# Key weights multiplied into both layers of a learned update, and four products as crossed 64x64 sets, in the first stage of a token tower

## The diff under test

Three new 128x128 weights are made once, ahead of the turns: `WK0 = Wk Ws0`, `WK1 = Wk Ws1` and `WKV = Wk - Wv`. With x the normalized token, the first layer's input is then `x WK0`, the second's is `x WK1 + s0 Ws1`, accumulated in one bank, and preds minus values is `x WKV + s0 + s1`. Neither `keys` nor `x1` is formed. The four products of x (rate, z0, the first part of z1, KV) are each made for both chunks at once by `crossed`: four 64x64 matmuls, each on one half of the rows and one half of the columns of the array. The second chunk comes out with its two images exchanged between the partition halves, and the gradient products of that chunk pair them again. x is evicted to a tile of its own, `xn`, and copied to `X` later by ScalarE. As x1 isn't there, the second layer's gradient is summed in two parts, from s0 (`g_1`) and from x (`g_2`, a third slot), and the second part is multiplied by Wk at the end, as the first layer's is. GpSimd's two sums fall away; `dd + s1` is VectorE's. The order of the steps is written out with the number of fills behind each; what is left of the 16 fills comes at the end of a turn.

```diff
...
-        wkq = sb("wkq", [128, 7, 128])
-        WK, WV, WA, W0, W1, W1T, WQ = range(7)
+        wkq = sb("wkq", [128, 11, 128])
...
-                        tail_copy("Tx1", x1T, 0, "x1T", "g1")
+                        tail_copy("Ts0", s0T, 0, "s0T", "g1")
...
-                            act.copy(X[:, bass.ds(it, 1), c, :], Bk[c][1][:, :]).then_inc(s["X"], 1)
-                        for c in range(2):
-                            act.wait_ge(s["K"], k.n[c])
-                            act.wait_ge(s["z0"], k.old)
-                            act.wait_ge(s["x1"], k.old)
-                            act.copy(keys[:, c, :], Bk[c][0][:, :]).then_inc(s["keys"], 1)
+                            act.wait_ge(s["KV"], k.old)
+                            act.wait_ge(s["kept"], k.old)
+                            act.copy(xn[:, c, :], Bk[c][1][:, :]).then_inc(s["X"], 1)
+                        for c in range(2):
+                            act.wait_ge(s["A"], k.n[c])
+                            act.wait_ge(s["D"], k.old)
+                            act.activation(tha[:, c, :], Bk[c][1][:, :], ACT.Tanh, bias=hbias[:, 2:3], scale=0.5).then_inc(s["tha"], 1)
                         for c in range(2):
                             act.wait_ge(s["z0"], k.n[c])
                             act.wait_ge(s["q0"], k.old)
+                            act.activation(s0[:, c, :], Bk[c][0][:, :], ACT.Silu, bias=bias[:, 0:1]).then_inc(s["s0"], 1)
+                        for c in range(2):
                             act.wait_ge(s["Z0"], k.old)
-                            act.activation(s0[:, c, :], Bk[c][1][:, :], ACT.Silu, bias=bias[:, 0:1])
-                            act.activation(q0[:, c, :], Bk[c][1][:, :], ACT.Tanh, bias=hbias[:, 0:1], scale=0.5).then_inc(s["a0"], 1)
+                            act.activation(q0[:, c, :], Bk[c][0][:, :], ACT.Tanh, bias=hbias[:, 0:1], scale=0.5).then_inc(s["a0"], 1)
                         for c in range(2):
                             act.wait_ge(s["z1"], k.n[c])
-                            act.wait_ge(s["d"], k.old)
+                            act.wait_ge(s["q1"], k.old)
+                            act.activation(s1[:, c, :], Bk[c][1][:, :], ACT.Silu, bias=bias[:, 1:2]).then_inc(s["s1"], 1)
                             act.wait_ge(s["Z1"], k.old)
-                            act.activation(s1[:, c, :], Bk[c][0][:, :], ACT.Silu, bias=bias[:, 1:2])
-                            act.activation(q1[:, c, :], Bk[c][0][:, :], ACT.Tanh, bias=hbias[:, 1:2], scale=0.5).then_inc(s["a1"], 1)
-                        for c in range(2):
-                            act.wait_ge(s["A"], k.n[c])
-                            act.wait_ge(s["D"], k.old)
-                            act.activation(tha[:, c, :], Bk[c][0][:, :], ACT.Tanh, bias=hbias[:, 2:3], scale=0.5).then_inc(s["tha"], 1)
+                            act.activation(q1[:, c, :], Bk[c][1][:, :], ACT.Tanh, bias=hbias[:, 1:2], scale=0.5).then_inc(s["a1"], 1)
+                        for c in range(2):
+                            act.wait_ge(s["X"], k.n[c])
+                            act.copy(X[:, bass.ds(it, 1), c, :], xn[:, c, :]).then_inc(s["kept"], 1)
...
+                dve.tensor_copy(wkq[:, WKT, :], MB[:, 128:256]).then_inc(w_set, 1)
+                dve.tensor_tensor(wkq[:, WKV, :], wkq[:, WK, :], wkq[:, WV, :], ALU.subtract).then_inc(w_set, 1)
+                dve.wait_ge(t_ps, 2)
+                dve.tensor_copy(wkq[:, WK0:WK0 + 2, :], MB[:, 256:512].rearrange("p (l n) -> p l n", l=2)).then_inc(w_set, 1)
...
-                        dve.tensor_tensor(grads[:, :, :], grads[:, :, :], GB[:, 0:2, :], ALU.add).then_inc(s["gacc"], 1)
+                        dve.tensor_tensor(grads[:, :, :], grads[:, :, :], GB[:, 0:3, :], ALU.add).then_inc(s["gacc"], 1)
...
-                    def slopes(sl, th, ready, p, q):
-                        for c in range(2):
-                            dve.wait_ge(s[ready], n[c])
-                            dve.scalar_tensor_tensor(th[:, c, :], sl[:, c, :], -1.0, th[:, c, :], ALU.add, ALU.mult).then_inc(s[p], 1)
-                        for c in range(2):
-                            dve.wait_ge(s[p], n[c])
-                            dve.scalar_tensor_tensor(th[:, c, :], sl[:, c, :], 1.0, th[:, c, :], ALU.add, ALU.subtract).then_inc(s[q], 1)
-
-                    slopes(s0, q0, "a0", "p0", "q0")
+                    def slope(c, sl, th, ready, p, q):
+                        dve.wait_ge(s[ready], n[c])
+                        dve.scalar_tensor_tensor(th[:, c, :], sl[:, c, :], -1.0, th[:, c, :], ALU.add, ALU.mult).then_inc(s[p], 1)
+                        dve.wait_ge(s[p], n[c])
+                        dve.scalar_tensor_tensor(th[:, c, :], sl[:, c, :], 1.0, th[:, c, :], ALU.add, ALU.subtract).then_inc(s[q], 1)
+
                     for c in range(2):
-                        dve.wait_ge(s["V"], n[c])
-                        dve.wait_ge(s["x1"], n[c])
+                        dve.wait_ge(s["KV"], n[c])
+                        dve.wait_ge(s["s0"], n[c])
                         dve.wait_ge(s["E"], old)
-                        dve.tensor_tensor(dd[:, c, :], x1[:, c, :], Bk[c][1][:, :], ALU.subtract).then_inc(s["d1"], 1)
-                    slopes(s1, q1, "a1", "p1", "q1")
+                        dve.tensor_tensor(dd[:, c, :], s0[:, c, :], Bk[c][0][:, :], ALU.add).then_inc(s["d1"], 1)
                     for c in range(2):
+                        dve.wait_ge(s["s1"], n[c])
+                        dve.wait_ge(s["d1"], n[c])
+                        dve.tensor_tensor(dd[:, c, :], dd[:, c, :], s1[:, c, :], ALU.add).then_inc(s["d"], 1)
                         dve.wait_ge(s["tha"], n[c])
                         dve.wait_ge(s["d"], n[c])
                         dve.scalar_tensor_tensor(dd[:, c, :], tha[:, c, :], 1.0, dd[:, c, :], ALU.add, ALU.mult).then_inc(s["D"], 1)
-                    for c in range(2):
+                        slope(c, s1, q1, "a1", "p1", "q1")
                         dve.wait_ge(s["D"], n[c])
                         dve.wait_ge(s["q1"], n[c])
                         dve.wait_ge(s["TZ1"], old)
                         dve.scalar_tensor_tensor(Z1[:, c, :], q1[:, c, :], 1.0, dd[:, c, :], ALU.mult, ALU.mult,
                                                  accum_out=zsum[:, 0, bass.ds(it * 2 + c, 1)]).then_inc(s["Z1"], 1)
                     for c in range(2):
+                        slope(c, s0, q0, "a0", "p0", "q0")
+                    for c in range(2):
                         dve.wait_ge(s["dx"], n[c])
                         dve.wait_ge(s["TZ0"], old)
                         dve.tensor_tensor(Z0[:, c, :], dd[:, c, :], Bk[c][1][:, :], ALU.add).then_inc(s["E"], 1)
-                    for c in range(2):
                         dve.wait_ge(s["E"], n[c])
                         dve.scalar_tensor_tensor(Z0[:, c, :], q0[:, c, :], 1.0, Z0[:, c, :], ALU.mult, ALU.mult,
                                                  accum_out=zsum[:, 1, bass.ds(it * 2 + c, 1)]).then_inc(s["Z0"], 1)
...
-                        pe.transpose(MB[:, 0:128], wkq[:, W1, :], ident).then_inc(t_ps, 1)
-                pe.wait_ge(w_set, 2)
+                        pe.transpose(MB[:, 0:128], wkq[:, W1, :], ident)
+                        pe.transpose(MB[:, 128:256], wkq[:, WK, :], ident).then_inc(t_ps, 1)
+                pe.wait_ge(w_set, 4)
+                pe.matmul(MB[:, 256:512], wkq[:, WKT, :], wkq[:, W0:W0 + 2, :].rearrange("p l n -> p (l n)"),
+                          start=True, stop=True).then_inc(t_ps, 1)
+                pe.wait_ge(w_set, 5)
...
-                    def mm(c, bank, w, mov):
-                        return pe.matmul(Bk[c][bank][:, :], wkq[:, w, :], mov, start=True, stop=True)
-
-                    def xk(c):
-                        return X[:, bass.ds(it, 1), c, :].rearrange("p a n -> p (a n)")
-
+                    def mm(c, bank, w, mov, start=True):
+                        return pe.matmul(Bk[c][bank][:, :], wkq[:, w, :], mov, start=start, stop=True)
 
                     def t_h(c):
                         pe.wait_ge(s["hT"], n[c])
-                        pe.wait_ge(s["tha"], old)
+                        pe.wait_ge(s["d1"], old)
...
-                    def k_(c):
-                        pe.wait_ge(s["X"], n[c])
-                        pe.wait_ge(s["Hs"], n[c])
-                        pe.wait_ge(s["x1T"], old)
-                        mm(c, 0, WK, xk(c)).then_inc(s["K"], 1)
+                    def crossed(bank, w, name, stop=True):
+
+                        for g in range(G):
+                            rows = slice(g * D, (g + 1) * D)
+                            for c in range(2):
+                                to = g if c == 0 else G - 1 - g
+                                last = pe.matmul(Bk[c][bank][to * D:(to + 1) * D, :], wkq[rows, w, rows],
+                                                 xn[rows, c, :], start=True, stop=stop)
```

(157 more changed lines are left out.)

## What the kernel has to compute

```python
xf = jnp.fft.rfft(patches, axis=-2, norm='ortho')
h = concatenate([x_real, x_imag], axis=-1) @ W.T            # (16, 1024, 64): B = 16 images, 1024 tokens
x = _layernorm(h)
keys, values = x @ Wk, x @ Wv                               # 64 x 64 weights
alr = (sigmoid(x @ Wlr + blr) * MAX_ALR).reshape(-1)
def _lmm(Ws, bs, x):
    for i in range(2):
        x = x + silu(x @ Ws[i] + bs[i])
    return x
loss = sum(mean((_lmm(Ws, bs, keys) - values) ** 2, -1) * alr)
gWs, gbs = grad(loss)(Ws, bs)                               # over all 16384 tokens
nWs, nbs = adamw_step(Ws, gWs), adamw_step(bs, gbs)
h = h + _lmm(nWs, nbs, x @ Wq)
h = h + experts(_layernorm(h))                              # top 2 of 16
```

## Where the time went without the edit

| | |
|---|---|
| median of 3 runs | 978.74 us (978.1 to 980.46) |
| the profiled execution's own time | 980.8 us |
| its span | 979.0 us |
| TensorE busy | 709.8 us (73%) |
| VectorE, ScalarE, GpSimd busy | 456.6, 312.0, 478.7 us |
| GpSimd's `x1` sum, 128x512 f32 | 16 times, 1615 ns each |
| mean granted TensorE clock | 0.874 of full speed |
| first stage | to about 330 us of the span |

### Profiler output for the unedited kernel

How to read it: one execution, slowest core, us unless ns; L and a number is a source line. 1 busy time by engine, 2 the same in 40 slices (tenths; PEclk the granted TensorE clock), 3 DMA queues, 4 the chain that set the end, 5 groups by cost and what they waited for, 6 DMA issues and landing times. The chain is left out here.

```text
span 979.0 us, 15302 instructions
## 1 busy us (share of the span) xinstructions
PE 709.8 (73%) x4034; PEld 461.5 (47%) x4035; DVE 456.6 (47%) x1022; ACT 312.0 (32%) x547; POOL 478.7 (49%) x467
## 2 busy tenths in 40 slices
PE   3799999999996698788753066777673477777660
PEld 3224424434433365455432055666663367676560
DVE  1245745754765458888887223323232132223230
ACT  0134444444344233333331033333331243333320
POOL 2020121121122005776776727777777277777774
PEclk9999999999998798988985578888988697878985
DMA  9985956966800481222121145555542333333320
GB/s 187 195 157 98 183 106 118 171 120 119 147 0 1 77 172 46 71 74 72 69 70 66 62 117 154 161 147 157 157 139 93 100 86 101 102 106 98 98 72 6
DMA packets 118113, 104.63 MB, mean 107 GB/s; under 512 B 27470, under 2 KB 111893, under 8 KB 118088
## 3 DMA queue, kind: packets, MB, share of 16 engines
q1 hardware_dynamic: 99400, 74.10, 36.9%
q0 software_dynamic: 17888, 30.06, 9.0%
q10 hardware_dynamic: 800, 0.16, 0.1%
HBM read 70.81 MB, written 35.58 MB: 109 GB/s over the span
## 5 line engine op out<-in xcount | busy, mean ns | idle before, releaser
L691 POOL DMA_INDIRECT routed_rows<-rows x128 | 136.8, 1068 | 92.8 <-issue 83.7
L1165 POOL DMA_INDIRECT out_dram<-cx x144 | 144.0, 1000 | 59.5 <-issue 41.5
L1161 POOL DMA_INDIRECT routed_rows<-cx x144 | 142.6, 991 | 62.2 <-issue 39.6
L1258 PE MATMUL ct<-cst,cx 128*128 128x128 f32 x288 | 51.4, 306 | 130.1 <-DMA cx<-routed_rows 129.9
L451 PE MATMUL tok<-xb,M 128*64 128x512 f32 x512 | 130.9, 621 | 12.8 <-DMA xb<-in_x_dram 12.8
L271 POOL TENSOR_TENSOR x<-keys,s 128x512 f32<-128x512 f32 x16 | 25.8, 1615 | 219.2 <-ACT q L331 219.2
L1211 DVE TENSOR_TENSOR chid<-cgl,ch 128x512 f32<-128x512 f32 x72 | 49.5, 687 | 161.2 <-ACT cgl L1183 161.2
L1233 PE MATMUL cyp<-w3s,chT 128*128 x576 | 96.7, 320 | 9.5 <-issue 5.6
L1258 PEld LDWEIGHTS ct<-cst,cx 128*128 128x128 f32 x288 | 34.0, 152 | 142.5 <-DMA cx<-routed_rows 142.4
L1233 PEld LDWEIGHTS cyp<-w3s,chT 128*128 128x128 f32 x576 | 82.6, 221 | 24.1 <-issue 24.0
L1203 DVE TENSOR_TENSOR cwy<-cyp,cx 128x256 f32<-128x256 f32 x72 | 30.6, 424 | 133.8 <-PE cyp L1233 133.7
(11 more groups left out here) (199 smaller groups left out, 1144.2 us busy)
## 6 DMA issues: line engine op xcount, KB each, us to landing
cx<-routed_rows SPq DMA_DIRECT2D x288, 98.5 KB
xb<-in_x_dram SPq DMA_DIRECT2D x32, 576.0 KB, 9.5
xb<-in_x_dram SPq DMA_DIRECT2D x32, 512.0 KB, 7.9
routed_rows<-pad SPq DMA_DIRECT2D x2, 1674.5 KB, 18.4
routed_rows<-cx POOLq DMA_INDIRECT x144
out_dram<-cx POOLq DMA_INDIRECT x144
xb<-in_x_dram SPq DMA_DIRECT2D x32, 64.0 KB, 7.6
w<-in_L_ffn_w_dram SPq DMA_DIRECT2D x4, 512.0 KB, 9.7
```

What stands on the lines that cost most here:

```text
L691: pool.indirect_dma_start(out=xs[0], out_offset=bass.IndirectOffsetOnAxis(ap=rows[r][:, t, SLOT:SLOT + 1].bitcast(U32), axis=0), in_=rows[ ...
L1161: pool.indirect_dma_start(out=xs[1], out_offset=bass.IndirectOffsetOnAxis(ap=xt[j][:, t, NEXT:NEXT + 1].bitcast(U32), axis=0), in_=xt[j][: ...
L1165: pool.indirect_dma_start(out=out_rows, out_offset=bass.IndirectOffsetOnAxis(ap=xt[j][:, t, ID:ID + 1].bitcast(U32), axis=0), in_=xt[j][:, ...
L1258: mm = pe.transpose(T1B[:, t * 128:(t + 1) * 128], xt[nxt.j][:, t, 0:2 * D], ident)
```

## A guess before measuring

TensorE was taken as the limit in the first stage's eight turns. Inner turns +14 us, first turn -2, last -6 made +6 us, the clock's chance and fewer matmul changes cancelling: 985 us, range 967 to 1000.

## Timing with the edit

Run time went up by 1.7%.

The changed kernel takes 995.62 us (median; 994.43 to 998.88), the kernel before in the same comparison 978.42 us: a ratio of 1.0172, 95% interval [1.0145, 1.0199], so 17.2 us slower. The profiled execution has a span of 993.1 us (before 979.0).

What follows compares the result with a forecast made beforehand.

Steps and rivals of the forecast that it cites:

- Inner turns, the work saved: First stage, each turn: four crossed sets save 3.4 us of TensorE, the third gradient set costs 1.2 us, 2.2 us net.
- fewer changes between kinds of matmul: First stage: saves 1 us a turn, taken to cancel the clock's half chance of another 12 us.
- The strongest reason against it: Crossed sets: quarters run one row half after the other, nothing of the 3.4 us is saved, time near 1000 us.
- Inner turns, the waits: Six inner turns: 3 us of waiting in each, some 1.5 us more at the second chunk's way back.
- the other term: Inner turns: some 1.5 us more where the second chunk's way back waits for VectorE's longer serial chain.
- The clock: Inner turns: clock falls to half after waiting without fills, 2 us a turn in about half of the cases.
- The first turn and the new weights: First stage: the first turn gives back 2 us; the new weights and the wider fold cost under 1 us.
- The last turn: Latency between x and the way back: gives back 6 us, as keys, their eviction and a GpSimd sum leave.

## Review

### Why the prediction had the direction right and the size too small

The forecast was 985 us (+0.7%), with 967 to 1000 as the range; the kernel took 995.6 us against 978.4 (+1.7%). The main cause of the loss is the place of the fills, the independent token products that fill TensorE's waits. A turn is the work on one pair of images; at its start TensorE does the gradient's tail of the pair before, and waits for the new token x. The new order has no fill between the start of a turn and the copy of x out of PSUM, so TensorE is idle for 3.0 us there in each inner turn, and its clock then falls to half. With three of the 16 fills moved into that stretch, and nothing else altered, the changed kernel took 970.8 us: 24.8 us less, and 7.6 us less than the kernel before.

- *Inner turns, the work saved.* Forecast: four crossed sets (four 64x64 products on the quarters of the array, in place of two full ones) save 3.4 us of TensorE and the third gradient set costs 1.2, so 2.2 us less per turn, and fewer changes between kinds of matmul give 1 us more. Measured: 34.3 us of work before, 31.7 after at full clock, so 2.6 us less. A product had been priced at 0.85 us; two in a row took 1.98. At 0.9 to 1.0 us each the sum of sets and gradient alone is 2.4 to 2.8 us, so no gain from fewer changes is seen. The quarters run at once: a set took 1.09 us, two full products 1.98. The strongest reason against it, one row half after the other, didn't occur; it was put near 1000 us, but by the forecast's own numbers it gives 985 + 6 x 3.4, some 1005 us, outside the range. The Trainium skill, TensorEngine Tiling (Array Packing), Available Configurations, has the array as four tiles in 64x64 mode; the trace agrees: a set of four took 1.09 us.
- *Inner turns, the waits.* Forecast: 3 us ahead of the token's transposes and 1.5 us elsewhere. Measured: 3.04 us, and idle time in a turn rose by 3.8 us in all (4.7 against 0.9), so 0.7 us elsewhere. The main wait held, the other term was twice too large. The wait was read off the one turn of the kernel before that had no fills, which showed 2.3 us of wait there.
- *The clock.* Forecast: 2 us a turn in half of the cases. The 6 us that this makes in six turns were set against 6 us for fewer changes between kinds of matmul, so that the sum of +6 us held nothing for the clock. This step failed. The clock fell in every turn of the changed kernel, and the gain set against it wasn't there. With three products of constants, read by nobody, in the empty stretch the changed kernel took 983.0 us, 12.6 us less, with the token no earlier; 9.1 us of it were in the six inner turns. The row that decided it had been read: in the last turn of the kernel before, behind nearly the same tail work, two products took 3.35 us instead of 1.98. With a longer wait forecast than the 2.3 us ahead of that row, the clock should have been counted nearly in full.
- *The first turn and the new weights.* Forecast 2 us less for the turn, and under 1 us for the new weights and the wider fold. Measured: the turn is 3.6 us shorter but starts 2.2 us later, so it ends 1.4 us earlier. Of the later start 1.2 us are the product of the new weights and the wait for its copy. What the wider fold costs wasn't measured.
- *The last turn.* Forecast: 6 us less, as keys, their eviction and a GpSimd sum leave a chain that is latency alone between x and the way back (the product that carries the second layer's gradient to the first). This step failed, by 8 us: the turn took 42.3 us instead of 40.5. The forecast piece was there, 5.6 us between x and the way back. But the sum stopped at that point. Behind it, the way back waits for a VectorE chain that goes chunk by chunk, and the first layer's slopes stand ahead of the next sum: 4.1 us more. The tail with its third gradient set, partly at half clock, takes 2.8 us more, the stretch ahead of x 0.6. With the slopes put back ahead of the difference of predictions and values this turn took 2.4 us less (39.9 us), 2.2 us of it in the stretch behind the way back. So about half of the 4.1 us is the place of the slopes; the rest stayed, with the second chunk's wait of 1.54 us for VectorE's chain. How the tail's 2.8 us divide between the third set and the clock wasn't measured.

The sum again, by what was measured: 17.1 us in six inner turns (3.8 us more idle and 2.6 us less work in each makes 7.2 us, clock 9.1, and 0.7 us because the first of them is longer than the others: it was so with fills or constants in the stretch too, and not with the first layer's slopes put back), 1.4 us back by the end of the first turn, 1.8 more in the last: 17.5 us, against 17.2 between the medians. That they agree so closely is in part luck, as the time behind the first stage varied by 5.8 us between the profiles.

Set beside the forecast of +14, -2 and -6 us, most of the miss is the last turn's (7.8 us). The inner turns are off by 3 us only because errors cancel: the clock's 9.1 us weren't in the sum, but 4 us of the waiting and 2.4 us of work, over the six turns, fell away against it.

GpSimd's two sums, which the change removes, gave nothing in the inner turns: there TensorE had waited for none of them. In the last turn it had waited 2.8 us for the first of the two, which is part of the 5.6 us won there.

The counter-test: the kernel before, with the six fills that stood in its tail and around the token's transposes moved to the end of the turn and no other change, took 1002.4 us, 24 us more. So a loss of this size needs none of the new arithmetic, which saves about 2.6 us of TensorE's work a turn; the order hid that.

### What to carry to other kernels

When work is taken off a nearly full TensorE, look first at which stretch of the turn the remaining independent work covers: three fills at the end of the turn cost 24.8 us more than the same three ahead of the awaited token. Price an empty stretch twice, for the wait and for the slower clock behind it. And follow a latency chain to the end of the stage before booking its gain: 5.6 us won between x and the way back were lost again, 4.1 us ahead of the last turn's tail and 2.8 us in it.

### What the runs showed of the hardware

- The clock fell after the wait, while TensorE was working again. Windows of the changed kernel around it (the token's transposes start at 239.60; the columns are those above, clock third from the end):

```profile
238.00:240.00 2.00, 0.40 (x4) 0.40 (x4) 1.71 (x6) 0.00 (x0) 0.00 (x0) 1.00 1.19 187
240.00:241.00 1.00, 1.00 (x20) 0.77 (x19) 0.15 (x1) 0.59 (x1) 0.00 (x0) 0.90 1.15 210
241.00:242.00 1.00, 1.00 (x6) 0.67 (x7) 0.00 (x0) 0.04 (x1) 0.00 (x0) 0.50 1.12 190
...
243.00:244.00 1.00, 1.00 (x8) 0.40 (x12) 0.35 (x1) 0.00 (x0) 0.00 (x0) 0.50 1.11 206
244.00:245.00 1.00, 1.00 (x16) 0.21 (x8) 0.00 (x0) 0.31 (x1) 0.00 (x0) 0.90 1.16 196
```

  The granted clock is 1.00 (2.4 GHz) through the wait of 3.04 us, and 0.50 (1.2 GHz) from about 1 us behind it until just after 244 us. In the kernel before with its six fills moved to the end of the turn, a wait of 2.0 us with the same work ahead was followed by full speed in three inner turns and by half speed in two; the first inner turn had a wait of 2.3 us and half speed behind it. The three at half speed were 1.6 us longer each. So one look at one turn doesn't tell whether the clock will fall. Timeline rows of that kernel, a turn with half speed behind the wait:

```profile
165.03 1.26 PE L478 MATMUL chain<-cst,xt 128*128 128x128 f32 x8 [2.00 <-DVE xt L402]
166.52 3.42 PE L487 MATMUL chain<-X,wkq 128*128 x4 [0.23 <-ACT X L320]
```

  And one with full speed:

```profile
243.19 1.26 PE L478 MATMUL chain<-cst,xt 128*128 128x128 f32 x8 [1.99 <-DVE xt L402]
244.68 1.98 PE L487 MATMUL chain<-X,wkq 128*128 x4 [0.23 <-ACT X L320]
```

- Products of constants that nobody reads kept the clock up: the changed kernel took 12.6 us less with 2.7 us of them in a turn. The Trainium skill, TensorE: Matmul & The Clock Gate, What's actually happening, says "the default state is throttled, and activity releases the throttle"; the run agrees: with the constants an inner turn reads 1.00, without them 0.95.
- In a crossed set, both row halves of the array write one PSUM bank, each to its own half of the partitions. The Trainium skill, TensorEngine Tiling (Array Packing), Gotcha 1, says that different row tiles can't access one PSUM bank at the same time. By that, as an estimate, a set of four would take as long as two full products one behind the other, 1.98 us here. It took 1.09 us, and the measurement decides.
